# Attention and mixture-of-experts layer on 8 cores: four buffers of attention rows in the output projection, and the shared expert's weights loaded at other places

### What does this kernel compute?

```python
attn = softmax(A1) - lam * softmax(A2)          # A1 = Q1 K1^T / sqrt(128), A2 likewise
O = rmsnorm(attn @ V) * rms_scale * (1 - LAMBDA_INIT)
x = layernorm(X + O.reshape(B, N, 2048) @ Wo.T)
shared_out = (silu(x @ shared_gate_w) * (x @ shared_up_w)) @ shared_down_w
probs, idx = top_k(softmax(x @ router_w), 2)
routed = sum over e of coeff[:, e] * ((silu(x @ gate_w[e]) * (x @ up_w[e])) @ down_w[e])
y = layernorm(x + routed + shared_out)
```

### What does the change do?

A fourth buffer of attention rows is added and the third pair of tiles is transposed in the last head as well (unit 248). The shared gate weights are loaded in the last head (unit 232), the up weights behind the residual rows of tile 12, and the down weights behind the expert weights of blocks 1 and 2. Buffers are laid out anew for it: the parts of an expert's weight slot no longer lie side by side, and the last four normalised tiles lie where the second row buffer was. Two waits are added for that, and the routing constants wait for tile 26 rather than tile 30.

```diff
-bOT = [17792, 21888, 25984]
-bX1 = [30080 + 1024 * j for j in range(32)]
-bSG, bSU = 62848, 71040
+bOT = [17792, 21888, 50560, 25984]
+bX1 = ([30080 + 1024 * j for j in range(20)] + [71040 + 1024 * j for j in range(8)]
+       + [21888 + 1024 * j for j in range(4)])
+bSG, bSU = 54656, 62848
...
-bSLOT = [91520, 30080, 50560]
+bEG = [91520, 30080, 71040]
+bEU = [95616, 34176, 75136]
+bED = [99712, 38272, 50560]
...
# sync_attn
-        if u in (240, 244):
+        if u in (240, 244, 248):
             n = (u - 240) // 4
             e.wait_ge(s["ot_out0"], 16 * 29)
+            if n == 2:
+                e.wait_ge(s["ot_out1"], 16 * 29)
+                e.wait_ge(s["pj_mm"], 96 * (H - 1))
             e.dma_start_transpose(out=c.AB[:, bOT[n]:bOT[n] + 4096].rearrange("p (k t) -> p k t", k=16),
                                   in_=c.E["OTK"][256 * n:256 * n + 256, :]).then_inc(s["ld_ot%d" % n], 16)
# gpsimd_attn
+        if u == 32 * 7 + 8:
+            e.wait_ge(s["pj_mm"], 96 * (H - 1))
+            e.dma_start(out=ab(bSG, 8192), in_=E["sgw"]).then_inc(s["ld_sg"], 16)
# tensor_wo
-            e.wait_ge(s["ld_ot%d" % (n % 3)], 16 * (n // 3 + 1))
+            e.wait_ge(s["ld_ot%d" % (n % 4)], 16 * (n // 4 + 1))
# scalar_x1
+    if j == 28:
+        e.wait_ge(s["wo_mm"], 28)
# gpsimd_wo
-        if j == 3:
-            e.dma_start(out=ab(bSG, 8192), in_=E["sgw"]).then_inc(s["ld_sg"], 16)
+        if j == 12:
             e.dma_start(out=ab(bSU, 8192), in_=E["suw"]).then_inc(s["ld_su"], 16)
-    e.wait_ge(s["wo_mm"], 30)
+    e.wait_ge(s["wo_mm"], 26)
     e.dma_start(out=af(fREV, 1168), in_=E["rcf"]).then_inc(s["ld_rc"], 16)
-    e.wait_ge(s["wo_mm"], 32)
-    e.dma_start(out=ab(bSD, 8192), in_=E["sdw"]).then_inc(s["ld_sd"], 16)
# sync_wo
-    for n in range(2, 16):
-        if n >= 3:
-            e.wait_ge(s["wo_mm"], 2 * (n - 2))
-        e.dma_start_transpose(out=c.AB[:, bOT[n % 3]:bOT[n % 3] + 4096].rearrange("p (k t) -> p k t", k=16),
-                              in_=E["OTK"][256 * n:256 * n + 256, :]).then_inc(s["ld_ot%d" % (n % 3)], 16)
-        if n >= 3:
-            sync_x1(e, c, s, 2 * n - 6)
-            sync_x1(e, c, s, 2 * n - 5)
-    for j in range(26, NT):
+    for n in range(3, 16):
+        if n >= 4:
+            e.wait_ge(s["wo_mm"], 2 * (n - 3))
+        e.dma_start_transpose(out=c.AB[:, bOT[n % 4]:bOT[n % 4] + 4096].rearrange("p (k t) -> p k t", k=16),
+                              in_=E["OTK"][256 * n:256 * n + 256, :]).then_inc(s["ld_ot%d" % (n % 4)], 16)
+        if n >= 4:
+            sync_x1(e, c, s, 2 * n - 8)
+            sync_x1(e, c, s, 2 * n - 7)
+    for j in range(24, NT):
         sync_x1(e, c, s, j)
# gpsimd_ffn
         gpsimd_weights(e, c, s, i)
+    e.wait_ge(s["wo_mm"], NT)
+    e.dma_start(out=ab(bSD, 8192), in_=E["sdw"]).then_inc(s["ld_sd"], 16)
     for b in range(3, NB):
```

More of the change, by code:

```diff
@@ L71 @@
 fST = [103808 // 2 + 20 * i for i in range(4)]
-fREV, fBIO, fTHR, fPIX = 27008 // 2, 28032 // 2, 29056 // 2, 29056 // 2 + 128
+fREV, fBIO, fTHR, fPIX = 17792 // 2, 18816 // 2, 19840 // 2, 19840 // 2 + 128
 fA = [(91520 + 1024 * i) // 2 for i in range(12)]
@@ L87 @@
 bSIL = [25984, 26496]
-bSLOT = [91520, 30080, 50560]
+bEG = [91520, 30080, 71040]
+bEU = [95616, 34176, 75136]
+bED = [99712, 38272, 50560]
 bYST = [42368, 46464]
-fFF = [(30080 + 2048 * i) // 2 for i in range(10)] + [(58752 + 2048 * i) // 2 for i in range(2)]
-bY1 = [50560 + 1024 * i for i in range(4)]
-bY2 = [54656 + 1024 * i for i in range(4)]
+fFF = [(30080 + 2048 * i) // 2 for i in range(10)] + [(50560 + 2048 * i) // 2 for i in range(2)]
+bY1 = [71040 + 1024 * i for i in range(4)]
+bY2 = [75136 + 1024 * i for i in range(4)]
 fS2 = [103808 // 2 + 80 + 16 * i for i in range(8)]
@@ L103 @@
     "ot_out0", "ot_out1",
-    "ld_wo", "ld_ot0", "ld_ot1", "ld_ot2", "ld_x0", "ld_x1", "ld_x2", "ld_x3", "wo_mm", "r_add", "r_st", "r_ag", "r_var",
+    "ld_wo", "ld_ot0", "ld_ot1", "ld_ot2", "ld_ot3", "ld_x0", "ld_x1", "ld_x2", "ld_x3", "wo_mm", "r_add", "r_st", "r_ag", "r_var",
     "r_ln", "r_rstd", "x1_norm", "x1_bf", "x1f_0", "x1f_1", "x1f_2", "x1f_3", "x1b_out", "xtt0", "xtt1", "xtt2", "xtt3",
@@ L608, in tensor_wo @@
             for hf in range(2):
-                mm = e.matmul(c.RP[j % 3][:, 512 * hf:512 * hf + 512], ab(bOT[n % 3] + 256 * ec + 128 * (j % 2), 128),
+                mm = e.matmul(c.RP[j % 3][:, 512 * hf:512 * hf + 512], ab(bOT[n % 4] + 256 * ec + 128 * (j % 2), 128),
                               ab(bWO + 1024 * ec + 512 * hf, 512), start=(ec == 0), stop=(ec == 15))
@@ L747, in tensor_gu @@
     for k in range(8):
-        w = ab(bSG + 1024 * k + 128 * f, 128) if shared else ab(bSLOT[b % 3] + 512 * k + 128 * f, 128)
+        w = ab(bSG + 1024 * k + 128 * f, 128) if shared else ab(bEG[b % 3] + 512 * k + 128 * f, 128)
         mm = e.matmul(c.GP[n % 2], w, ab(bXT[q % 3] + 512 * k, 512), start=(k == 0), stop=(k == 7))
@@ L758, in tensor_gu @@
     for k in range(8):
-        w = ab(bSU + 1024 * k + 128 * f, 128) if shared else ab(bSLOT[b % 3] + 4096 + 512 * k + 128 * f, 128)
+        w = ab(bSU + 1024 * k + 128 * f, 128) if shared else ab(bEU[b % 3] + 512 * k + 128 * f, 128)
         mm = e.matmul(c.UP[n % 2], w, ab(bXT[q % 3] + 512 * k, 512), start=(k == 0), stop=(k == 7))
@@ L783, in tensor_down_routed @@
                 mm = e.matmul(c.DP[d % 2][:, 512 * hf:512 * hf + 512], ab(bHE[b % 2] + 512 * f + 128 * i, 128),
-                              ab(bSLOT[b % 3] + 8192 + 1024 * f + 512 * hf, 512), start=(f == 0), stop=(f == 3))
+                              ab(bED[b % 3] + 1024 * f + 512 * hf, 512), start=(f == 0), stop=(f == 3))
         mm.then_inc(s["down_mm"], 1)
@@ L1098, in gpsimd_weights @@
         e.wait_ge(s["up_mm"], gu_n(b, 3) + 1)
-    e.indirect_dma_start(out=ab(bSLOT[i], 4096), out_offset=None, in_=E["WG"], in_offset=w).then_inc(s["ld_g%d" % i], 16)
-    e.indirect_dma_start(out=ab(bSLOT[i] + 4096, 4096), out_offset=None, in_=E["WU"], in_offset=w).then_inc(s["ld_u%d" % i], 16)
+    e.indirect_dma_start(out=ab(bEG[i], 4096), out_offset=None, in_=E["WG"], in_offset=w).then_inc(s["ld_g%d" % i], 16)
+    e.indirect_dma_start(out=ab(bEU[i], 4096), out_offset=None, in_=E["WU"], in_offset=w).then_inc(s["ld_u%d" % i], 16)
     if b >= 3:
         e.wait_ge(s["down_mm"], 4 * (b - 2))
-    e.indirect_dma_start(out=ab(bSLOT[i] + 8192, 4096), out_offset=None, in_=E["WD"], in_offset=w).then_inc(s["ld_d%d" % i], 16)
+    e.indirect_dma_start(out=ab(bED[i], 4096), out_offset=None, in_=E["WD"], in_offset=w).then_inc(s["ld_d%d" % i], 16)
 def gpsimd_gather(e, c, s, t):
```

### Where does the old version spend its time?

One profiled execution on the slowest core, in us unless ns is written; L12 is line 12 of the kernel. 1 busy time (PEld: TensorE's weight loads), 2 busy tenths in 40 slices (PEclk: granted clock), 3 DMA queues, 4 the chain that ended last, 5 costly groups with the idle time before them and its releaser, 6 DMA issues.

```text
span 4166.9 us, 72627 instructions; the slowest of 8 cores (4101.6 to 4166.9 us)
## 1 busy us (share of the span) xinstructions
PE 3827.7 (92%) x24231; PEld 2321.0 (56%) x24231; DVE 2143.9 (51%) x4295; ACT 2490.3 (60%) x4716; POOL 360.9 (9%) x444
## 2 busy tenths in 40 slices
PE   8899899999999999899999979956885999999997
PEld 7566567676667666657667745523332444444443
DVE  2565466666666666556666656632441111111587
ACT  1877688887888888778888879911120233333221
POOL 0000000000000000000000000000006011111321
PEclk9998899999999999999999999978997999999998
DMA  9887898999989999989898899899975988888664
GB/s 194 144 162 138 129 169 158 173 166 163 166 163 166 180 164 159 146 161 159 168 168 159 161 167 159 159 107 176 237 179 211 252 254 252 254 253 237 209 194 146
DMA packets 1407307, 745.79 MB, mean 179 GB/s; under 512 B 1324498, under 2 KB 1324660, under 8 KB 1392628
## 3 DMA queue, kind: packets, MB, share of 16 engines
q1 hardware_dynamic: 1327892, 378.70, 54.2%
q0 software_dynamic: 46560, 271.22, 26.7%
q10 hardware_dynamic: 32496, 91.24, 7.0%
HBM read 378.30 MB, written 170.92 MB: 132 GB/s over the span
## 4 chain that ended last, share of the span: by engine, by line
PE 73%; DMA 8%; ACT 7%; SPq 4%; issue 3%; DVE 3%; POOL 2%; ACTq 0%; DVEq 0%; POOLq 0%
PE PS L374 18%; PE PS L385 17%; PE PS L256 10%; ACT AB L435 7%; PE PS L760 7%; PE PS L749 7%; DMA AB<-AB 6%; PE PS L259 5%; PE PS L783 5%; SPq L704 3%; PE PS L798 2%; PE PS L609 2%; POOL XS L1134 1%; DMA AB<-XS 1%; DMA AB<-XN 1%
## 5 line engine op out<-in xcount | busy, mean ns | idle before, releaser
L435 ACT ACTIVATE AB<-PS 128x1024 bf16<-128x1024 f32 x2048 | 2076.1, 1023 | 443.0 <-PE PS L374 304.3
L385 PE MATMUL PS<-AB 128*128 128x256 bf16 x8192 | 1242.1, 275 | 74.5 <-DMA AB<-AB 71.7
L374 PE MATMUL PS<-AB 128*128 128x512 bf16 x4096 | 1231.1, 382 | 43.7 <-ACT AB L435 24.8
L385 PEld LDWEIGHTS PS<-AB 128*128 128x128 bf16 x8192 | 805.1, 98 | 619.1 <-issue 119.3
L465 DVE TENSOR_TENSOR AB<-AB 128x2048 bf16<-128x2048 bf16 x512 | 602.1, 1217 | 5.6
L490 DVE CAST AB<-PS 128x256 bf16<-128x256 f32 x672 | 283.1, 421 | 510.9 <-PE PS L256 354.6
L256 PE MATMUL PS<-AB 128*128 128x256 bf16 x4096 | 532.2, 276 | 0.5 <-DVE AB L241 0.5
L374 PEld LDWEIGHTS PS<-AB 128*128 128x128 bf16 x4096 | 354.4, 98 | 252.5 <-issue 217.3
L899 DVE TENSOR_TENSOR AB<-AB,PS 128x512 bf16<-128x512 bf16 x188 | 128.1, 687 | 663.0 <-PE PS L760 658.2
L840 ACT ACTIVATE AB<-PS 128x512 bf16<-128x512 f32 x188 | 112.4, 598 | 594.5 <-PE PS L749 576.0
L256 PEld LDWEIGHTS PS<-AB 128*128 128x128 bf16 x4096 | 405.2, 99 | 51.4 <-issue 0.6
(11 more groups left out here) (128 smaller groups left out, 1774.3 us busy)
## 6 DMA issues: line engine op xcount, KB each, us to landing
AB<-XS ACTq DMA_DIRECT2D x112, 512.0 KB, 4.5
YS<-AB ACTq DMA_DIRECT2D x31, 1024.0 KB, 13.3
WG<-gw POOLq DMA_DIRECT2D x16, 1024.0 KB, 12.7
XS<-AB POOLq DMA_DIRECT2D x64, 256.0 KB, 4.0
WU<-uw POOLq DMA_DIRECT2D x16, 1024.0 KB, 10.6
WD<-dw POOLq DMA_DIRECT2D x16, 1024.0 KB, 9.6
AB<-XN POOLq DMA_DIRECT2D x32, 512.0 KB, 11.3
X1F<-AB SPq DMA_DIRECT2D x32, 512.0 KB, 7.1
```

Of the source, the lines that this page charges most:

```text
L374: mm = e.matmul(c.SP[br][:, 512 * b:512 * b + 512], ab(bQ[h % 2] + 4096 * br + 128 * qt, 128), ab(bK[h % 2] + 4096 * br + k0 + 512 * b, 51 ...
L385: mm = e.matmul(c.OV[v % 2], ab(bPT[v % 3] + 128 * kt, 128), ab(bV[(v // 32) % 2] + 256 * kt, 256), start=(kt == 0), stop=(kt == 31))
L435: e.activation(ab(dst + 1024 * j, 1024), c.SP[br], AF.Exp, scale=SCALE, accum_out=af(fD[u % 2] + 4 * br + j, 1)).then_inc(s["exps"], 1)
```

### How fast was the old version?

| | before |
|---|---|
| time, median of 3 runs | 4278.57 us (4176.09, 4278.57, 4367.57) |
| the profiled execution's own time | 4168.61 us |
| its span on the slowest core (core 5) | 4166.9 us |
| spans of the 8 cores | 4101.6 to 4166.9 us |
| TensorE matmul busy | 3827.7 us (92%) |
| ScalarE, VectorE, GpSimd busy | 2490.3, 2143.9, 360.9 us |
| DMA moved | 745.79 MB, mean 179 GB/s |

### What was predicted before the run?

Where the change acts, TensorE was taken to wait for one queue's transfers (SyncE's). The sum -50 - 8 + 10 + 20 + 5 = -23 us led from 4168.6 to about 4146; forecast 4155 us, between 4100 and 4290, upper side kept wide.

### Did it help?

The edit cost 1.4% of the run time.

The changed kernel took 4280.87 us, median of 4 executions (4245.62 to 4658.96), beside 4227.86 us for the kernel before (4 executions, 4176.09 to 4367.57). The ratio to before is 1.014, interval 1.0083 to 1.0197: 1.4% slower, where the prediction's sum was 23 us less (its forecast 4155 us, between 4100 and 4290). The profiled execution took 4246.08 us (before 4168.61).

What follows compares the result with a forecast made beforehand.

Steps and rivals of the forecast that it cites:

- The stall at the head of the projection: Head of the output projection: of TensorE's 59.66 us idle time 10 stay, a gain of 50 us.
- The last tile's wait: End of the projection, beside the third load: the 11.11 us wait goes for the most part, a gain of 8.
- The gate load in the last head: Last head, issued just behind the output weights, half as large as these: should cost about 10 us.
- The up load in the middle of the projection: Middle of the projection, where transfers already bind: costs a third of the 59.66 us, 20 us.
- The down load behind the dispatch: Third load, now beside the expert stage's first transposes: costs 5 us.
- The rival that the prediction named: Gate and up loads each stall the queue as long as the pair did: 62 us more, about 4230; slower 0.06.

### Why was the prediction wrong?

**The outcome and its cause.** The change was measured at 1.014 of the time before (1.0083 to 1.0197), and the forecast's sum was 23 us less. The main cause is that the change's own sum is about zero, near -5 us: it takes a stall away at one place and gives it back at three. The 1.4% itself came with a lower clock and with the longer form of the dispatch on the slowest core, and is not shown to come from the change.

The prediction has no term in its sum for a lower clock, only a wide upper side, and some cores had one: the slowest core ran its setup and the first 600 us of attention, which the change doesn't touch, at 0.86 and 0.82 of the clock, and made 333 matmuls fewer in those 600 us than the slowest core of before, about 47 us at the 4273 matmuls per 600 us that it made at a clock of 0.99; its setup took 126 us in place of 108 to 110. The slowest core of before lost some time to the clock as well. Of the 77.6 us between these two cores, 50.1 stand there when the projection begins (14 of them a longer wait in the last head); the projection is 20.1 us shorter, the dispatch 43.1 longer, the rest 4.6 longer. The 43.1 us are mostly two forms of the dispatch that both kernels have: the core after had several waits of about 20 us (208.3 us; cores of before in that form took 184 to 209), the core before one long wait (165.2 us).

Run again, the same program took 4170.44 and 4172.01 us in its profiled executions, beside 4168.61 before, and over the dies with a mean clock of 0.96 or more the mean span is 4140.6 us after and 4138.7 before, 2 +- 5 us apart. So neither 23 us less nor 1.4% more is the change's where the clock is high. Why the clock was lower, and whether the change has a part in it, was not found.

**The stall at the head of the projection: right in kind, too large in size.** The prediction took 59.66 us of idle time, left 10 and booked 50. It did go, to 3.5 us on the mean of the cores. But 59.66 us was the slowest core's; the mean over the cores of before is 41.7, so the gain was 38 us. That it was the two loads and not the buffers is shown: with four buffers and the loads at their old places the first wait stayed at 23 to 50 us and the projection at 349.2 us, against 348.4 before.

**The last tile's wait (by the timeline that of tile 30, the last but one): right.** 8 us booked; on the mean it fell from 11.8 to 3.2 us.

**The gate load in the last head: right.** 10 us booked, from half of the output weights' wait of 20.4; the wait there grew from 20.3 to 31.9 us on the mean, and was 16.6 to 19.0 with the three loads cut to 128 columns.

**The up load in the middle of the projection: near on the mean, not in kind.** 20 us were booked, as a third of the stall at the head. With the loads cut the projection takes 307.9 us, with them whole 314 to 326, so 6 to 18 us. But what a core pays depends on the order: in three executions of the changed kernel the longest wait in the projection was 25 to 48 us on 12 of the 14 cores where a row transpose had been issued just ahead of the load (8 and 17 on the other two), and 13 us at most on the 10 where the load came first, as with the loads cut. With the load held back until the transpose had landed, it landed in 13.7 to 17.3 us on seven of eight cores, and the projection took 308.9 us.

**The down load behind the dispatch: the step that failed.** 5 us were booked, without a working; in its old place the load landed in 14.3 us, beside transposes of single tiles; in its new place it is issued while the transposes of dispatched rows are in flight, lands in 30 to 49 us where the trace has its landing, and TensorE's second wait there grows from at most 2.4 us to 23 to 64. On the cores that have the dispatch with one long wait it took 165 to 168 us before and 191 to 228 after; on the others 184 to 209 before and 183 to 211 after, so there the load costs nothing to be seen. On the mean of the cores the dispatch takes 198 to 202 us in place of 182.2. With this load alone put back, the second wait fell to 3.82 us at most and the dispatch with one long wait to 163 to 170 us; with the load held back until the third transpose had landed, to 1.62 and 163 to 170.

With the measured terms, means over the cores, the sum is -38 - 9 + 12 + 12 + 18 = -5 us, where -23 had been forecast: nothing that the scatter between executions would leave visible. The stall at the head and the down load were mis-sized by 12 and 13 us, both the same way. The rival that the prediction named, the gate and up loads each stalling the queue as long as both had at the head, was nearer in kind, though the largest give-back came from the third load, which it left out.

### What carries over to other kernels?

A load that stalls a queue of DMA transposes is not made cheap by another place if transposes are in flight there too: look for a stretch without them, or issue the load just after one has landed and ahead of the next. Price a wait on all cores, not on the slowest. Before a result of 1% is explained by the change, compare, core by core, the stages that the change doesn't touch, and ask whether the two slowest cores went through each stage in the same form.

### What did the runs show of the hardware?

**A load and a transpose, by their order.** A 2 MB load from GpSimd's queue that narrows f32 to bf16 landed in 15 to 22 us when the next row transpose of 256 rows was issued after it, even by only 0.15 us, and in up to 62 us when the transpose was issued up to 1.8 us ahead. Then all transfers crawl, not only the transpose. Busy tenths of the 16 DMA engines and GB/s in 40 slices of 2900 to 2958 us on core 7 after, the load issued at 2903.29:

```profile
DMA  9999999211547978969889988999998899555019
GB/s 115 333 310 226 126 204 70 12 12 12 15 23 35 90 196 133 159 109 127 135 136 200 156 75 82 75 85 63 84 53 32 41 60 23 15 14 20 15 45 346
```

For long stretches 12 to 60 GB/s are moved, where slices of 9 us of the whole projection mostly have 140 to 290, and the rate is back at 346 when the load has landed. At 12 GB/s the engines are busy for 0.1 to 0.2 of the time, at 23 to 60 later on mostly for 0.8 to 0.9. The Trainium skill, page "DMA: Bandwidth & Descriptors", section "Queues, rings and completion order", says that a DMA engine takes turns between queues packet by packet. In this stretch GpSimd's queue (the load and residual rows) moved 3.15 MB in 432 packets and SyncE's (the transposes and stores) 2.73 MB in 6746. If these are the packets that take turns, turns of one each would favour the load, and a transpose would indeed stand back; but that rule alone gives no reason why the order of issue should matter or the total rate fall, and here it did both. What makes the rate fall is open.

**Two forms of the dispatch.** While 64 scatters of 256 KB are under way, some cores wait once, 55 to 63 us, for the dispatched rows, and others have several waits of about 20 us on TensorE (core 5 after, 19.34 and 19.78 us of "issue", for which the profile has no releaser), beside which ScalarE and VectorE wait for 15 to 47 us at a time, with no releaser on this core either:

```profile
3090.55 3.57 PE L757 MATMUL PS<-AB 128*128 128x512 bf16 x8 [19.34 <-issue]
3113.90 3.57 PE L768 MATMUL PS<-AB 128*128 128x512 bf16 x8 [19.78 <-issue]
```

The second form was on cores 0 to 3 before and on 4 to 7 after, so it changes from execution to execution. It makes the dispatch 20 to 40 us longer by itself (184 to 209 us before, against 165 to 168) and hides the down load's wait. What the engines wait for there was not tried.
